# Unread TensorE products in an attention and product-key FFN kernel: eight more at the start, ten new ones in the second half

## What was changed

The unread products at the start go from 14 to 22. In the second half TensorE runs one unread product of 512 columns (a float16 identity on the part of X that the first half filled) after every second row of the first block that VectorE builds, six in all, and one after each of the four blocks of 64 narrow products. VectorE raises a new semaphore after each of those rows but the last.

```diff
@@ -236,6 +236,7 @@
         distances = sem("distances")
         found, paired = sem("found"), sem("paired")
         act_rows = sem("act_rows")
+        row_step = sem("row_step")
         built, w_mm, weighted = sem("built"), sem("w_mm"), sem("weighted")
         up_mm, fin, out_sent = sem("up_mm"), sem("fin"), sem("out_sent")
         act_chain, dve_chain, pool_chain = sem("act_chain"), sem("dve_chain"), sem("pool_chain")
@@ -243,7 +244,7 @@
         LAST, HALF = GROUPS - 1, TILES // 2
         LATE_PAIRS = 6
         RATE_STEPS, TABLE_STEPS = 4, 10
-        WARM = 14
+        WARM = 22
         EARLY = 3
         ACT_ROWS = 3, 3
 
@@ -475,11 +476,20 @@
                 model_width(0, 0, NB)
                 residual(1)
 
+                def keep_warm():
+
+                    pe.matmul(bank[5], ident_h[:, :], X[:, 0, 0:4, :, :].rearrange("p t i j -> p (t i j)"), start=True, stop=True)
+
+                for n in range(RS - ACT_ROWS[1] - 1):
+                    if n % 2:
+                        pe.wait_ge(row_step, n + 1)
+                        keep_warm()
                 for n in range(2):
                     pe.wait_ge(built, 2 + n)
                     pe.wait_ge(act_rows, 2 + n)
                     for b in range(n * NB // 2, (n + 1) * NB // 2):
                         expert_weights(1, b)
+                        keep_warm()
                 for b in range(0, NB, 2):
                     model_width(1, b, b + 2)
 
@@ -1044,6 +1054,8 @@
                     for t in ROW_BLOCKS[m]:
                         for i in range(RS - ACT_ROWS[m]):
                             ins = dve.tensor_scalar(X[:, m, t, i, :], rowid[:, m, t, :], float(RC * i), None, ALU.is_equal)
+                            if m == HALVES - 1 and t.start == 0 and i < RS - ACT_ROWS[m] - 1:
+                                ins.then_inc(row_step, 1)
                         ins.then_inc(built, 1)
 
                 def weighted_block(m, b):
```

## The computation

```python
x = x + scan(layernorm(x))          # 8 x 512 tokens, width 128
#   decay = sigmoid(x @ W_decay + b);  u = x @ W_spec (complex)
#   h_t = decay * rot * h_(t-1) + u_t;  out = [re, im] @ W_out
x = x + ffn(layernorm(x))
#   q = batchnorm(x @ w_q)          # mean, variance over all tokens
#   sim = q . keys                  # 8 heads, 2 axes, 32 keys
#   best 8 of each axis, best 8 of their sums: 8 experts of 1024 per head
#   out = sum(softmax(score) * gelu(x . down[expert]) * up[expert])
```

## Baseline

| what | value |
|---|---|
| time before, median of 3 runs | 152.05 us (152.0 to 157.71) |
| profiled execution, its own time beside its span | 152.92 us, span 150.9 us |
| spans of cores 0 to 7 | 149.8, 149.5, 150.9, 145.5, 148.7, 147.8, 145.9, 150.9 us |
| busy, core 2 | PE 113.4 (75%), DVE 116.2 (77%), ACT 74.8 (50%), POOL 77.5 (51%) |
| first and last rotation (L877) start, core 2 | 17.12 and 62.03 us |
| the same, core 3 | 12.91 and 57.65 us |
| 7 to 8 us, core 2: PE records, clock | 10, clock 1.00 |
| 117 to 121 us, narrow products of the first half | PE busy 4.00 us, clock 0.50 |
| chain of waits: 20 products of L430 (128 columns, f16) from 124.36 | 2.33 us, clock 0.50 |
| chain of waits: 32 records of L462 from 142.59 | 5.79 us |

### Its profile

How to read it: one execution, slowest core, us unless ns; L and a number is a source line. 1 busy time by engine, 2 the same in 40 slices (tenths; PEclk the granted TensorE clock), 3 DMA queues, 4 the chain that set the end, 5 groups by cost and what they waited for, 6 DMA issues and landing times.

```text
span 150.9 us, 3136 instructions; the slowest of 8 cores (145.5 to 150.9 us)
## 1 busy us (share of the span) xinstructions
PE 113.4 (75%) x1028; PEld 86.7 (57%) x1028; DVE 116.2 (77%) x637; ACT 74.8 (50%) x152; POOL 77.5 (51%) x148
## 2 busy tenths in 40 slices
PE   2917887984999999989799999705002969939993
PEld 2904446634967649567689934204002958829992
DVE  2493496999599597997368499999999999999400
ACT  3046675525756763736610425644993104998001
POOL 5077196789989998569809087571105231100000
PEclk9985799999599999999999879995555555796559
DMA  6799990000000000000000000000000000000101
GB/s 71 203 318 316 322 324 17 4 0 0 2 2 0 0 4 0 0 2 0 0 4 0 0 2 0 0 2 0 0 0 4 7 0 4 0 0 4 39 0 35
DMA packets 2175, 6.37 MB, mean 42 GB/s; under 512 B 240, under 2 KB 624, under 8 KB 1776
## 3 DMA queue, kind: packets, MB, share of 16 engines
q1 hardware_dynamic: 2160, 6.18, 13.9%
HBM read 5.92 MB, written 0.26 MB: 41 GB/s over the span
## 4 chain that ended last, share of the span: by engine, by line
DVE 38%; PE 30%; POOL 20%; ACT 5%; DMA 3%; issue 3%; SPq 0%; DVEq 0%; POOLq 0%; ACTq 0%
DVE bidx L982 7%; POOL rs L678 6%; DVE X L1046 5%; POOL pin L704 4%; POOL nm L676 4%; PE bank L462 4%; DVE eprod L1016 4%; DVE best L975 3%; DVE posu L997 3%; DMA x_sb<-x 3%; POOL gcos L711 3%; PE pair_bank L282 2%; DVE rot L877 2%; PE pair_bank L283 2%; PE bank L318 2%
## 5 line engine op out<-in xcount | busy, mean ns | idle before, releaser
L444 PE MATMUL pair_bank<-Yw,X 128*128 128x16 f16 x128 | 7.0, 174 | 14.4 <-DVE X L1046 14.4
L678 POOL TENSOR_TENSOR rs<-ve,half_pow 128x4 f32<-128x4 f32 (+1 forms) x17 | 17.1, 1008 | 0.0
L502 ACT ACTIVATE xn<-x_sb,sh,rs 128x128 f32<-128x128 f32 x28 | 11.6, 484 | 9.8 <-POOL sh L679 9.0
L492 ACT ACTIVATE xn<-x_sb,sh,rs 128x128 f32<-128x128 f32 x30 | 12.4, 485 | 7.5 <-POOL sh L679 7.5
L444 PEld LDWEIGHTS pair_bank<-Yw,X 128*128 128x128 f16 x128 | 6.9, 103 | 14.9 <-DVE X L1046 14.9
L295 PE MATMUL bank<-scan_sb,gcos 128*128 128x128 f32 x64 | 13.4, 293 | 1.8 <-POOL gcos L711 1.8
L893 DVE TENSOR_TENSOR_SCAN state<-decay,pin 128x512 f32<-128x512 f32 x8 | 9.8, 1225 | 6.0 <-POOL pin L704 5.9
L837 DVE BATCH_NORM_STATS2 st<-x_sb 128x6 f32<-128x128 f32 x56 | 12.1, 278 | 2.6 <-DMA x_sb<-x 2.3
L318 PEld LDWEIGHTS bank<-xn 128*128 128x128 f32 x64 | 7.9, 190 | 9.1 <-ACT xn L502 7.7
L296 PE MATMUL bank<-scan_sb,gsin 128*128 128x128 f32 x64 | 13.1, 288 | 0.0
L711 POOL TENSOR_TENSOR gcos<-state,table 128x512 f32<-128x512 f32 x8 | 10.7, 1333 | 4.4 <-DVE state L893 4.4
(11 more groups left out here) (165 smaller groups left out, 322.5 us busy)
## 6 DMA issues: line engine op xcount, KB each, us to landing
x_sb<-x SPq DMA_DIRECT2D x8, 256.0 KB, 7.5
key_sb<-key_w SPq DMA_DIRECT2D x1, 1296.0 KB, 11.7
wq_sb<-query_w SPq DMA_DIRECT2D x1, 1024.0 KB, 14.9
expert_sb<-expert_w SPq DMA_DIRECT2D x1, 1024.0 KB, 16.6
scan_sb<-scan_w SPq DMA_DIRECT2D x1, 320.0 KB, 6.4
out_dram<-bias SPq DMA_DIRECT2D x2, 128.0 KB, 2.1
small<-small_w SPq DMA_DIRECT2D x1, 65.0 KB, 1.9
```

Of the source, the lines that this page charges most:

```text
L444: pe.matmul(o, hot(m, t), Yw[:, m, t, 0, :], start=True, stop=False)
L678: chain.wait(chain.done(pool.tensor_tensor(rs[:, g, c], ve[:, g, c], half_pow[:, c], ALU.pow)))
```

## Measured

New time over old: 0.9924, so faster.

| | before | changed |
|---|---|---|
| time, median of 20 runs each | 152.34 us (151.54 to 157.71) | 152.65 us (150.39 to 155.6) |
| ratio, 95% interval | | 0.9924 [0.9896, 0.9953] |
| profiled execution: time, span of the slowest core | 152.92, 150.9 us | 150.94, 149.0 us |
| profiled spans of cores 0 to 7 | see above | 148.8, 148.9, 148.6, 148.4, 146.5, 149.0, 147.2, 148.0 us |

The change makes the kernel 0.76% faster, about 1.2 us of 152.3. The medians seem to say the opposite because they also hold executions in which one die ran at a lower clock or which took over 1.5% more than the fastest of their kernel, eleven of the 20 of the changed kernel; all ratios and mean spans here leave those out.

The account below looks back on a forecast made before the run. The slowest core's span was taken to bound the kernel, losing time to half clock at both ends. Start gain 1.5 us, tail taken as cancelling: 152.05 - 1.5, near 150.5 us, range 148.5 to 152.6.

Parts of the forecast that it names:

- The step on the warm-up: First stage, late-input core: eight more warm-up products hold full clock; 1.4 us back at rotation, up to 0.45 at transposes, taken 1.5.
- The step on the cadence: First to last rotation: cores 2 and 3 keep the same cadence, ending 4.38 us apart, so the first-stage loss stays.
- The step on early cores: First stage, early-input cores: transposes pushed back 1 to 2 us, mostly meeting slack; core 1 (149.5 us) could come close.
- The step on the tail: Second half: clock held, about one chance in two, gains 1.1 us; otherwise loses up to 1.9; taken as cancelling.

## Looking back

### Why the prediction came close, and what in it was off

Main cause. The kernel got 0.76% faster (0.9924 [0.9896, 0.9953], and 0.9948 [0.9911, 0.9985] when measured again) because TensorE kept its full clock through more of the first spectrum products on the cores whose input comes late. With the longer warm-up alone the mean span of a core fell by 1.25 us, from 148.06 to 146.81; the kernel's time, which is that of the slowest core, gave 0.9964 [0.9923, 1.0004], by itself not clear of no gain. About 1 us of the 1.25 is found at the first spectrum: as a mean of eight cores the second rotation came 11.1 to 12.0 us after the first normalisation in the four profiles with 14 warm-up products and 10.4 to 10.8 us in the four with 22, whatever else they had. The unread products of the second half are no part of the gain: alone they made the kernel 0.42% slower [0.13, 0.71], and on the mean span the two parts add up to the whole (-1.25 and +0.47 us, -0.83 measured for both).

**The step on the warm-up: it gives back 1.4 us at the first rotation and up to 0.45 us at the transposes, taken as 1.5.** The mechanism held. On a late core where the clock used to fall, the first 512-column product took 2.05 us and the first rotation came 7.0 to 7.5 us after the first normalisation; where it now holds, 1.10 and 5.2 us, so 1.8 to 2.3 us are won. But in the profiled execution the clock still fell on four of the six cores with an input that late, at 13.2 to 14.0 us instead of 10.1 to 11.9, and they came to 6.0 to 6.7 us. So the size came out right as a mean of more on some cores and less on others, which the step did not foresee. Over the late cores the second rotation moved from 12.19 to 10.86 us after the first normalisation: 1.33 us, close to the 1.5.

The Trainium skill states in "TensorE: Matmul & The Clock Gate", section "What's actually happening", that the hardware's window of activity runs freely and does not restart with the kernel, and gives that as the reason why the clock changes at a different place from run to run. The trace agrees as far as it goes, for the place does change: with the longer warm-up alone the same idle time of 2.7 us before the first second moments in the fourth group made the clock fall on one core (2.09 us for those products) and not on another (1.16 us).

**The step on the cadence: what is won or lost at the first rotation stays to the last, since the slowest core and the fastest keep the same pace.** True of the two cores compared, not of all, and the gain of one core was taken for the gain of the kernel. Between the fourth and fifth rotation the clock falls on some cores, and the interval is 6.9, 8.0 or 9.3 us. The time is that of the slowest of eight cores, so one core that falls is enough. The longer warm-up alone brought the mean core 1.25 us and the slowest 0.74 (150.07 to 149.33). When, with the longer warm-up and without the products of the second half, ten more unread products filled the idle time between these rotations, every core had 6.9 us, the slowest core came to 148.66 us, 1.45 less than the 150.11 before, and the ratio to 0.9892 [0.9848, 0.9936]. That this fall is what held the slowest core back is likely and not shown beyond noise: the two intervals overlap, and the mean core gained no more with the filling (1.18 us) than without.

**The step on early cores: their transposes are pushed back by 1 to 2 us, but most of that meets slack.** With the longer warm-up alone, the two cores with the earliest input started their first spectrum product 4.3 us after their first normalisation and not 3.1, 1.2 us later, and reached the first rotation after 6.4 us, where the two early cores of the kernel before on which the clock held took 5.2 and 5.6. At the second rotation 11.2 to 11.3 us stood against 10.2 and 10.7, so 0.5 to 1.1 us remained. On the other two early cores before, on which the clock fell, it was 11.3 and 12.2 us, no less than with the longer warm-up. In the profiled execution of the changed kernel the slowest core is the one with the latest input, so the delay of the early ones cost nothing there; in the profile with the longer warm-up alone an early core was the slowest, at 148.2 us, with a fall in its fourth group.

**The step on the tail: the clock either holds and 1.1 us are won, or the four products on the path cost up to 1.9 us, and the two are taken as cancelling.** The price of the four was right: 0.23 us at full and 0.44 us at half clock were measured, for 0.23 and 0.47 forecast. On the slowest core of the kernel before, the clock came back at 146.9 us and not at 146.6, so 4.3 us and not 4 of the model-width products ran at half clock. Neither branch came. On all eight cores the clock fell during the narrow products, 5.8 to 9.1 us after the row build had begun. It came back 13.0 us after the start of the row build as a mean of eight cores, where it was 13.4 before and 13.0 in the profile with the longer warm-up alone, whose second half is unchanged: no earlier beyond the scatter. But the model-width products started 1.01 us later, and so ran a shorter time at half clock (1.5 us on the slowest core, 4.3 before) and took 4.91 us and not 5.67. The second half as a whole came to 0.3 us more in the profile, 0.47 us in the mean span of a run with this part alone. Taking it as zero is one likely reason why the forecast gain of 1.5 us was more than the measured 1.2, beside the cadence; that the forecast came so near owes something to chance, as the tail was set to nothing between +1.1 and -1.9.

What the ten are worth: the six in the row build only move the fall later (with them alone, 5.5 to 6.8 us after the build begins instead of 1.3 to 3.7), into narrow products whose pace the clock hardly sets, and the model-width products still take 5.53 us. With the four behind the blocks alone the model-width products took 4.79 us and not 5.67, and started 1.67 us later. The clock came back 13.4 us after the start of the row build with these four and without them, so they did not bring it back. They delayed the products behind them by 1.67 us, at half clock half of such a delay is given back (0.84 us, and 0.88 was measured), and the rest is lost.

### What to carry to other kernels

Fill idle time of TensorE ahead of wide products on the critical path, and only where the filler ends before the real work is ready; filler that stands on the path has to win back its own time. The four here won back about half of theirs, and only because the work behind them was pushed out of a stretch at half clock. Before calling a shorter product a gain, read from the trace whether the clock came back earlier or the product only started later. When the time is that of the slowest of several cores, read a clock effect from all cores of the trace: the gain of the mean core and that of the kernel differ, and another fall of the clock on any core can take up the difference.

### What the runs showed of the hardware

- The narrow products did not hold the clock, and hardly needed it. Back to back, products of 16 columns started 25.3 ns apart at full and 26.7 ns apart at half clock (27.4 ns in the changed kernel), 1.6 and 1.7 us for a block of 64. On every core of the changed kernel the clock fell from 1.00 to 0.50 among them, with TensorE busy throughout. The Trainium skill gives a floor of about 25 ns from start to start for small products in "TensorE: Matmul & The Clock Gate", section "Wait — 56ns, not 53.3ns?"; the trace agrees.
- Four products of 512 columns among the narrow ones did not bring the full clock back earlier: it came 13.4 us after the start of the row build with them and without, as a mean of eight cores.
- The length of an idle stretch does not alone decide whether the clock falls. The same 2.7 us in the fourth group brought a fall on six of eight cores in one profiled execution and on two, three or four in the others. A fall moved the fifth rotation by 0.9 to 1.1 or by 2.4 us, of which the next interval gave 0.5 back.
